# The softplus of a selective scan's step as one ScalarE activation

### What is the reference?

```python
xc = silu(conv(xi) + conv_b)                 # 256 channels, 512 tokens per batch
dt_r, Bp, Cp = split(xc @ W_x, [64, 80])
dt = jax.nn.softplus(dt_r @ W_dt + b_dt)     # the step: 512 x 256 per batch
A = -jnp.exp(A_log)                          # 256 x 16
# for each of the 16 states:
dA = jnp.exp(dt[..., None] * A)
h = dA * h + dt[..., None] * B_i[:, None, :] * x_i[..., None]
y = jnp.einsum('bds,bs->bd', h, C_i)
```

### What does the change do?

ScalarE's Softplus activation, with the bias in it, writes the step directly. The functions `take_dt`, `softplus_log`, `make_dt` and `add_relu` go. The calls of the others stay in their order, but for `silu_z(0, 0)` in ScalarE's opening, which now stands after `discount(0, 4)`. The negated exponential of A_log is made on ScalarE alone. The bank `misc` is released by `dt_ready` in place of `dt_cut`.

```diff
-    EXP_LOG, SILU = "natural_log_exp_and_others", "silu_and_others"
+    EXP, SILU, SOFTPLUS = "exp_and_others", "silu_and_others", "softplus"
 GpSimd and VectorE
-            def add_relu(b, h):
-                pool.wait_ge(dt_cut, NH * b + h + 1)
-                G.tensor_tensor(dt[:, h], dt[:, h], u[:, h], ALU.add).then_inc(dt_ready, 1)
...
-            def make_dt(b, h):
...
-                dve.wait_ge(sp_ready, n + 1)
-                V.scalar_tensor_tensor(misc_bank[:], misc_bank[:], -1.0, sp_t[:], ALU.add, ALU.subtract).then_inc(dt_step, 1)
-                dve.wait_ge(dt_step, n + 1)
-                V.tensor_tensor(dt[:, h], dt[:, h], misc_bank[:], ALU.subtract).then_inc(dt_cut, 1)
 ScalarE
-            def take_dt(b, h):
...
-                A.activation(sp_t[:], misc_bank[:], ACT.Abs, bias=bdt[:, h:h + 1])
-                A.activation(u[:, h], misc_bank[:], ACT.Relu, bias=bdt[:, h:h + 1]).then_inc(dt_taken, 1)
-
-            def softplus_log(b, h):
...
-                A.activation(sp_t[:], sp_t[:], ACT.Exp, scale=-1.0).then_inc(sp_step, 1)
-                acte.wait_ge(sp_step, 2 * n + 1)
-                A.activation(misc_bank[:], sp_t[:], ACT.Identity, bias=1.0).then_inc(sp_step, 1)
-                acte.wait_ge(sp_step, 2 * n + 2)
-                if b:
-                    acte.wait_ge(u_ready, NH * (b - 1) + h + 1)
-                A.activation(dt[:, h], misc_bank[:], ACT.Ln).then_inc(sp_ready, 1)
+            def decay_rates():
+                table(EXP)
+                acte.wait_ge(early_loaded, 16 * EARLY)
+                A.activation(a_neg[:], a_exp[:], ACT.Exp).then_inc(a_ready_exp, 1)
+                acte.wait_ge(a_ready_exp, 1)
+                A.activation(a_neg[:], a_neg[:], ACT.Copy, scale=-1.0).then_inc(a_ready, 1)
+
+            def step_size(b, h):
+                table(SOFTPLUS)
+                acte.wait_ge(dt_ps, NH * b + h + 1)
                 if b:
                     acte.wait_ge(u_ready, NH * (b - 1) + h + 1)
+                    acte.wait_ge(dA_ready, UNITS * (b - 1) + NS * (h + 1))
+                A.activation(dt[:, h], misc_bank[:], ACT.Softplus, bias=bdt[:, h:h + 1]).then_inc(dt_ready, 1)
 
             def discount(b, k):
                 n, h, s = UNITS * b + k, k // NS, k % NS
-                table(EXP_LOG)
+                table(EXP)
 ScalarE, iteration(i)
                 discount(ahead, 21)
-                take_dt(far, 0)
                 normalize_f(cur)
                 discount(ahead, 22)
-                softplus_log(far, 0)
+                step_size(far, 0)
                 discount(ahead, 23)
...
                 discount(far, 0)
-                take_dt(far, 1)
-                softplus_log(far, 1)
+                step_size(far, 1)
                 discount(far, 1)
 TensorE, project_dt(b, h)
-                claim("misc", dt_cut, NH * b + h + 1)
+                claim("misc", dt_ready, NH * b + h + 1)
```

More of the change, by code:

```diff
@@ L439, in opening @@
-                weigh(1, 3); bu(2, 15); weigh(1, 4); bu(3, 0); times_c(2, 29); bu(3, 1); weigh(1, 5); bu(3, 2)
-                weigh(1, 6); times_c(3, 1)
+                scales_x(0); scales_x(1); bu(0, 0); bu(0, 1); bu(0, 2); bu(0, 3); bu(0, 4); times_c(0, 1)
+                bu(0, 5); make_u(0, 1); times_c(0, 5); bu(0, 6); times_c(0, 9); bu(0, 7); bu(0, 8)
+                times_c(0, 13); bu(0, 9); bu(0, 10); times_c(0, 17); bu(0, 11); bu(0, 12); times_c(0, 21)
+                bu(0, 13); bu(0, 14); bu(0, 15); make_u(1, 0); bu(1, 0); times_c(0, 23); times_c(0, 25)
@@ new lines, in opening @@
+                bu(1, 1); times_c(0, 29); bu(1, 2); times_c(1, 1); scales_x(2); bu(1, 3); scales_o(0)
+                bu(1, 4); bu(1, 5); times_c(1, 5); bu(1, 6); make_u(1, 1); scales_x1(0); bu(1, 7)
+                times_c(1, 9); bu(1, 8); bu(1, 9); times_c(1, 13); bu(1, 10); bu(1, 11); bu(1, 12)
+                times_c(1, 17); bu(1, 13); bu(1, 14); times_c(1, 21); times_c(1, 23); bu(1, 15); make_u(2, 0)
+                times_c(1, 25); bu(2, 0); bu(2, 1); weigh(0, 3); weigh(0, 4); times_c(1, 29); bu(2, 2)
@@ new lines, in opening @@
+                weigh(0, 5); bu(2, 3); bu(2, 4); weigh(0, 6); scales_x(3); times_c(2, 1); weigh(0, 7)
+                bu(2, 5); scales_o(1); weigh(0, 8); weigh(0, 9); bu(2, 6); bu(2, 7); scales_x1(1)
+                times_c(2, 5); weigh(0, 10); make_u(2, 1); weigh(0, 11); times_c(2, 9); bu(2, 8); bu(2, 9)
+                weigh(0, 12); times_c(2, 13); times_c(2, 17); weigh(0, 13); bu(2, 10); bu(2, 11); bu(2, 12)
+                scales_f(0); times_c(2, 21); bu(2, 13); make_u(3, 0); bu(2, 14); times_c(2, 23)
@@ L442, in iteration @@
+                times_c(2, 25); weigh(1, 3); bu(2, 15); weigh(1, 4); bu(3, 0); times_c(2, 29); bu(3, 1)
+                weigh(1, 5); bu(3, 2); weigh(1, 6); times_c(3, 1)
             def iteration(i):
@@ L489, in closing @@
             def closing():
[L490 to L500, removed]
+                bu(7, 3); weigh(5, 7); bu(7, 4); bu(7, 5); times_c(7, 5); scales_o(6); weigh(5, 8); bu(7, 6)
+                weigh(5, 9); make_u(7, 1); bu(7, 7); weigh(5, 10); bu(7, 8); weigh(5, 11); scales_x1(6)
+                weigh(5, 12); bu(7, 9); weigh(5, 13); times_c(7, 9); times_c(7, 13); bu(7, 10); scales_f(5)
+                bu(7, 11); bu(7, 12); times_c(7, 17); bu(7, 13); times_c(7, 21); bu(7, 14); times_c(7, 23)
+                weigh(6, 3); times_c(7, 25); weigh(6, 4); bu(7, 15); weigh(6, 5); weigh(6, 6); times_c(7, 29)
+                weigh(6, 7); weigh(6, 8); weigh(6, 9); scales_o(7); weigh(6, 10); scales_o(8); scales_x1(7)
+                weigh(6, 11); scales_x1(8); weigh(6, 12); weigh(6, 13); scales_f(6); weigh(7, 3); weigh(7, 4)
+                weigh(7, 5); weigh(7, 6); weigh(7, 7); weigh(7, 8); weigh(7, 9); weigh(7, 10); weigh(7, 11)
+                weigh(7, 12); weigh(7, 13); weigh(8, 3); scales_f(7); weigh(8, 4); weigh(8, 5); weigh(8, 6)
+                weigh(8, 7); weigh(8, 8); weigh(8, 9); weigh(8, 10); weigh(8, 11); weigh(8, 12); weigh(8, 13)
+                scales_f(8)
             opening()
@@ L532, in take_xnT, with load_softplus @@
                 A.copy(xnT[:, TAPS - 1:], in_bank("xnT", b)).then_inc(xnT_ready, 1)
-            def load_exponentials():
-                table(EXP_LOG)
+            def load_softplus():
+                table(SOFTPLUS)
             def silu_conv(b, h):
@@ L552, in take_xproj @@
                 A.copy(xproj[:], in_bank("xp", b)[0:XP]).then_inc(xp_ready, 1)
-            def take_dt(b, h):
[L555 to L558, removed]
-                if b:
-                    acte.wait_ge(bu_ready, UNITS // 2 * (b - 1) + NS // 2 * (h + 1))
-                A.activation(sp_t[:], misc_bank[:], ACT.Abs, bias=bdt[:, h:h + 1])
-                A.activation(u[:, h], misc_bank[:], ACT.Relu, bias=bdt[:, h:h + 1]).then_inc(dt_taken, 1)
-            def softplus_log(b, h):
[L565 to L569, removed]
-                A.activation(sp_t[:], sp_t[:], ACT.Exp, scale=-1.0).then_inc(sp_step, 1)
-                acte.wait_ge(sp_step, 2 * n + 1)
-                A.activation(misc_bank[:], sp_t[:], ACT.Identity, bias=1.0).then_inc(sp_step, 1)
-                acte.wait_ge(sp_step, 2 * n + 2)
+            def decay_rates():
[5 more added lines that the diff above has]
+            def step_size(b, h):
+                table(SOFTPLUS)
+                acte.wait_ge(dt_ps, NH * b + h + 1)
                 if b:
                     acte.wait_ge(u_ready, NH * (b - 1) + h + 1)
-                A.activation(dt[:, h], misc_bank[:], ACT.Ln).then_inc(sp_ready, 1)
+                    acte.wait_ge(dA_ready, UNITS * (b - 1) + NS * (h + 1))
+                A.activation(dt[:, h], misc_bank[:], ACT.Softplus, bias=bdt[:, h:h + 1]).then_inc(dt_ready, 1)
             def discount(b, k):
                 n, h, s = UNITS * b + k, k // NS, k % NS
-                table(EXP_LOG)
+                table(EXP)
                 if n == 0:
@@ L671, in opening @@
-                take_yT(1, 0); discount(1, 30); discount(1, 31); discount(2, 0); take_dt(2, 1)
-                softplus_log(2, 1); discount(2, 1); discount(2, 2); discount(2, 3); silu_tile(0, 6)
+                normalize_x(0); take_xnT(0); silu_conv(0, 0); silu_conv(0, 1); load_softplus(); take_xproj(0)
+                step_size(0, 0); decay_rates(); discount(0, 0); discount(0, 1); discount(0, 2)
+                step_size(0, 1); discount(0, 3); discount(0, 4); silu_z(0, 0); silu_z(0, 1); discount(0, 5)
@@ new lines, in opening @@
+                discount(0, 6); normalize_x(1); discount(0, 7); discount(0, 8); take_xnT(1); discount(0, 9)
+                discount(0, 10); discount(0, 11); discount(0, 12); silu_conv(1, 0); discount(0, 13)
+                discount(0, 14); discount(0, 15); discount(0, 16); silu_conv(1, 1); discount(0, 17)
+                discount(0, 18); take_xproj(1); discount(0, 19); discount(0, 20); discount(0, 21)
```

(85 more changed lines are left out.)

57 lines of the change are left out of this document (1 added, 56 removed).

### What did one profiled run look like?

How to read it: one execution, slowest core, us unless ns; L and a number is a source line. 1 busy time by engine, 2 the same in 40 slices (tenths; PEclk the granted TensorE clock), 3 DMA queues, 4 the chain that set the end, 5 groups by cost and what they waited for, 6 DMA issues and landing times.

```text
span 651.4 us, 10772 instructions
## 1 busy us (share of the span) xinstructions
PE 577.1 (89%) x3570; PEld 464.1 (71%) x3570; DVE 603.5 (93%) x1121; ACT 527.2 (81%) x807; POOL 578.1 (89%) x408
## 2 busy tenths in 40 slices
PE   7559677989998999999998999999998987999996
PEld 5246563678676886777777776787777776788896
DVE  5999999999999999999999999999999999998543
ACT  2888676898998999898998989898898979785642
POOL 1399799899989999999999999999999999997444
PEclk9779697889998999999999999999999998999999
DMA  8680670363004710156005620166001930010000
GB/s 225 237 356 20 252 268 17 133 259 131 17 18 182 276 80 18 68 227 259 17 13 195 256 93 17 69 227 260 1 0 30 394 131 1 1 34 2 17 1 16
DMA packets 28439, 78.41 MB, mean 120 GB/s; under 512 B 4161, under 2 KB 19681, under 8 KB 20193
## 3 DMA queue, kind: packets, MB, share of 16 engines
q1 hardware_dynamic: 28384, 77.74, 32.4%
HBM read 75.11 MB, written 2.62 MB: 119 GB/s over the span
## 4 chain that ended last, share of the span: by engine, by line
POOL 29%; PE 19%; DVE 12%; issue 9%; ACT 2%; DMA 1%; SPq 0%; POOLq 0%; DVEq 0%; ACTq 0%
POOL hb L407 14%; POOL act L421 5%; DVE s_ps L880 5%; POOL hb L414 4%; PE f_ps L1293 3%; PE y_ps L1211 2%; PE misc_bank L1162 2%; DVE hb L887 2%; PE g_ps L1254 2%; PE u_ps L1254 2%; DVE hb L880 1%; POOL dt L392 1%; POOL u L396 1%; PE g_ps L1256 1%; PE u_ps L1256 1%
## 5 line engine op out<-in xcount | busy, mean ns | idle before, releaser
L407 POOL TENSOR_TENSOR hb<-u,b_all 128x1024 f32<-128x1024 f32 x128 | 303.4, 2377 | 11.6 <-PE y_ps L1211 8.3
L880 DVE TENSOR_TENSOR_SCAN s_ps<-s_ps,hb 128x512 f32<-128x512 f32 x184 | 222.1, 1218 | 3.2 <-ACT s_ps L590 3.2
L590 ACT ACTIVATE s_ps<-dt,a_neg 128x512 f32<-128x512 f32 x256 | 169.3, 685 | 29.1 <-DVE hb L887 20.5
L515 ACT ACT_TABLE_LOAD x115 | 147.5, 1283 | 2.7 <-PEq L1490 0.7
L1211 PE MATMUL y_ps<-ident,hb 128*128 128x128 f32 x1024 | 145.6, 279 | 2.7 <-POOL hb L414 2.0
L1211 PEld LDWEIGHTS y_ps<-ident,hb 128*128 128x128 f32 x1024 | 123.2, 145 | 26.4 <-issue 12.9
L421 POOL TENSOR_TENSOR act<-act,w_feat 128x512 f32<-128x512 f32 (+1 forms) x99 | 114.6, 1161 | 23.6 <-DVE act L959 20.9
L887 DVE TENSOR_TENSOR hb<-s_ps,c_all 128x512 f32<-128x512 f32 x184 | 122.3, 676 | 0.9
L643 ACT ACTIVATE silu_g<-g_ps 128x512 f32<-128x512 f32 (+3 forms) x126 | 69.4, 551 | 48.1 <-PE g_ps L1256 41.2
L959 DVE TENSOR_TENSOR act<-silu_g,u_ps 128x512 f32<-128x512 f32 (+3 forms) x126 | 77.7, 617 | 21.6 <-PE u_ps L1256 14.6
L414 POOL TENSOR_TENSOR hb<-hb,c_all 128x512 f32<-128x512 f32 x72 | 92.2, 1284 | 0.4 <-DVE hb L880 0.2
(11 more groups left out here) (173 smaller groups left out, 904.3 us busy)
## 6 DMA issues: line engine op xcount, KB each, us to landing
b_all<-bc_dram SPq DMA_DIRECT2D x32, 1024.0 KB, 6.7
c_all<-bc_dram SPq DMA_DIRECT2D x32, 1024.0 KB, 5.4
xln<-in_L_attn_x_dram SPq DMA_DIRECT2D x8, 256.0 KB, 3.1
x<-in_L_attn_x_dram SPq DMA_DIRECT2D x8, 256.0 KB, 6.6
out_dram<-y_out SPq DMA_DIRECT2D x7, 256.0 KB, 3.0
c_all<-in_L_ffn_wg_dram SPq DMA_DIRECT2D x1, 704.0 KB, 6.8
c_all<-in_L_ffn_wu_dram SPq DMA_DIRECT2D x1, 704.0 KB, 4.6
w_down<-in_L_ffn_wd_dram SPq DMA_DIRECT2D x1, 704.0 KB, 12.9
```

The source lines that it names most:

```text
L407: G.tensor_tensor(hb[:, n % SLOTS:n % SLOTS + 2], u[:, h].unsqueeze(1).broadcast_to([P, 2, L]), b_all[:, s:s + 2], ALU.mult).then_inc(bu_r ...
L515: A.preload_act_table_set(name)
L590: A.activation(s_ps[:, n % BANKS], dt[:, h], ACT.Exp, scale=a_neg[:, h, s:s + 1]).then_inc(dA_ready, 1)
L880: V.tensor_tensor_scan(h_of, s_ps[:, n % BANKS], hb[:, n % SLOTS], 0.0, ALU.mult, ALU.add).then_inc(scan_done, 1)
```

### How long did it take before?

| what | us |
|---|---|
| median of 3 runs | 652.56 (652.07 to 652.63) |
| profiled execution | 653.38 |
| its span | 651.4 |
| VectorE (DVE) busy | 603.5 (93%), 1121 instructions |
| GpSimd (POOL) busy | 578.1 (89%), 408 |
| TensorE (PE) busy | 577.1 (89%), 3570 |
| ScalarE (ACT) busy | 527.2 (81%), 807 |
| of it table loads | 147.5, 115 of 1283 ns |
| chain that ended last | POOL 29%, PE 19%, DVE 12%, issue 9% |

### What happened to the run time?

About level: a run takes 0.5% more time than it did.

The kernel after the change takes 656.14 us (median of 5 runs, 654.59 to 656.73), the kernel before 652.56 (5 runs, 652.07 to 652.68): a ratio of 1.005, with a 95% interval of 1.0037 to 1.0063. It is slower by 3.6 us where 15 us less were forecast. The profiled execution took 656.73 us, its span is 654.9.

What follows compares the result with a forecast made beforehand. VectorE and GpSimd were taken to bind each batch together. Of a 19 us bound, 14.5 us were to arrive, plus half a microsecond at the start: 15 us less, to 637.5 us, between 631 and 646.

Steps and rivals of the forecast that it cites:

- What bounds the kernel: Repeated batches: VectorE and GpSimd bind together; relieving both by 2.75 and 2.55 us per batch allows 2.5 us.
- ScalarE comes out even: ScalarE's step: five activations of 3.09 us become one activation and two loads, 3.23 us; 2 us more in all.
- The three quarters that arrive: Whole kernel: of the 19 us bound from 15 GpSimd additions, about three quarters arrive, 14.5 us.
- Half a microsecond gained at the start: Opening: the first step no longer waits for the trip through VectorE and GpSimd, half a microsecond less.
- The way to a slower time: ScalarE gives no decay factor for 3.2 us, sixteen times; 1.9 us lost against 1.2 saved; near 664 us; slower 0.04.

Runs made afterwards that it cites:

- the run with all three mended: Kernel after the change with the step made by Exp, first silu of z put back, second gating of y one scan later: 644.51 us, ratio 0.9879.

### Why was the prediction wrong?

**The account in short.** The forecast was 15 us less, and 3.6 us more were measured. Two runs split this up. With VectorE and GpSimd relieved and ScalarE's five activations left as they were, 4.8 us were gained. Putting load, softplus, load in the place of the five activations took back 5.1 us (653.0 us against 647.9), and the moved silu of z cost 3.1 us (656.1 against 653.0). So the relief was worth a third of what was forecast, and two changes on ScalarE whose cost in time was put at nothing ate it and more; the three add up to 3.4 of the 3.6 us. The main cause of the missing gain is that other chains with almost no slack stand right behind the two busiest engines, at both steps of a batch, so that their busy time alone does not set the period; at the first half's step the new loads then took back what had come through. (A step is the softplus of one half of a batch.)

**What bounds the kernel.** The prediction took two engines, VectorE at 71.3 and GpSimd at 71.0 of 72 us, as what sets the period of a batch, and expected the period to follow their work down. This step failed by the largest amount, 15 us forecast (14.5 of them the relief, half a microsecond the start) against 4.8. With VectorE's two and GpSimd's one instruction per step left out and ScalarE untouched, the kernel took 647.9 us against 652.7, and the period fell from 72.73 to 71.94 us, not by the 2.5 us that were read from the busy times. Behind an engine that was 99% busy stood other chains with almost no slack, one at each step of a batch: by the starts of the scans, of 1.33 us taken away at each step, the first half's let 0.5 us through in that run and the second half's 0.27.

**ScalarE comes out even.** This step failed too. In total it was right: 527.2 us busy before, 527.4 after, with 28 more loads at the measured 1283 ns and a softplus of 0.69 us. But a total is not a place. Two of the five old activations stood one decay factor earlier, so only three lay between two factors at the first half's step; the new load, softplus, load lies there whole. The gap between those factors grew from 2.42 to 4.00 us, VectorE waits 1.15 us per batch for decay factors where it waited for none, and the first half's relief of 1.33 us is gone. Against the five activations this costs 0.54 us per batch (72.48 against 71.94 us) and 5.1 us in all. The loads are also the largest single item that a run took out of the changed kernel: with the step made by Exp, whose table the decay factors already use, so that the loads around it fall away (and the softplus curve with them), the kernel took 646.1 us in place of 656.1, its period was 71.29 us in place of 72.48, and the wait for decay factors fell to 0.15 us per batch.

The Trainium skill, page "ScalarE: Activation LUTs", section "What ACT_TABLE_LOAD costs", has about 1283 ns for a load, the same for every set; this trace agrees, all 143 loads took 1283 ns. It adds about 1380 ns of drain for every switch; no such gap shows here: a load starts 0.02 us after the end of the activation ahead of it, and the next activation starts 1.29 us after the start of the load (358.06 to 359.35). The same page, section "Table sets: the hidden batching unit", advises to batch calls by set, not by function. By that rule the old exp and log cost no load next to the exponentials and the single softplus costs two; the run with one table agrees, with 113 loads in place of 143 and its 10 us.

**The three quarters that arrive.** The forecast took 14.5 us of 19 to arrive, a guess for fixed orders and a nearly full TensorE. At the second half's step 0.27 us of 1.33 arrive, with the loads, without them, or with the five activations. There the chain is: VectorE's product frees one of three banks, ScalarE makes a decay factor, loads silu's table, makes the silu of a gate tile, and VectorE gates. It needs 2.7 us and had 0.3 us of slack before the change; that it is the limit is read from the traces. Moving the gating of y behind the next scan changed nothing (656.3 us): the wait of 0.91 us for TensorE's sum only became one of 0.97 us for that silu.

**Half a microsecond gained at the start.** The first scan did come 0.69 us earlier. But the diff also moved the first silu of z behind five decay factors, next to the second one that needs the same bank; the prediction said nothing of it. VectorE waits 3.56 us there. With that call alone put back the kernel took 653.0 us, 3.1 less. The prediction's half microsecond itself was about right in size.

**The way to a slower time.** The prediction named the right mechanism, no decay factor for the length of load, softplus, load, but set it at 1.9 us lost at each of sixteen steps against 1.2 gained, and gave it too small a chance. Measured in the repeated batches, the pause takes back 0.54 us of the 0.79 that the relief brings per batch, and only at the first half's step, so the period still falls, from 72.73 to 72.48 us. What makes the whole kernel slower is the first two batches, where it comes to be 4.5 us behind: 2.6 us of this go with the silu alone put back, and 4.7 with the loads alone away.

What remains open: the run with all three mended took 644.5 us, 8.2 less than before, and its period stays at 71.30 us. The chain through silu's table load is read from its trace as the limit and was not tested by taking it away.

### What carries over to other kernels?

Where several engines are 89 to 99% busy under fixed orders, the busy sum of an engine says little on what relieving it is worth: look at the place where the instruction stands and at how long the next engine's product would be late, in the timeline, not in the totals. A function that needs a table of its own costs two loads wherever it stands between others; five cheap activations in the table that is already there can be the better deal, and were here by 5.1 us. And a call that the diff moves in passing deserves a line in the sum: here a single one cost 3.1 us. Moving the steps to save loads cost 14.2 us over the changed kernel; its trace shows TensorE waiting 2.02 us for the bank that the step is read from, and VectorE 1.96 us for a silu that now stands behind the step.

### What did the runs show of the hardware?

All 143 table loads, for the sets of exp, silu and softplus, take 1283 ns, and the next activation starts 1.29 us after the load started; the softplus with a bias from PSUM takes 688 ns, an exp in its place 672 ns. Less load on two engines did not make the rest of their work quicker: removing 22 us of VectorE's work and 18 us of GpSimd's left the costliest of the remaining instructions at their old durations (the scan 1218 ns in both kernels, GpSimd's product with B 2377 and 2372 ns).
